# Attention and bit-linear FFN on one core: one transposed key pair in another bank, and ACT's attention program without loops for the least key count

## The chip, the core and the metric

The kernel runs on one core of a Trainium2 chip. Its engines are PE (TensorE: matmuls and transposes), DVE (VectorE), ACT (ScalarE), POOL (GpSimd) and SP (SyncE, which here issues the transfers); they run their own instruction streams and are kept in order by semaphores. The metric is the device time of one execution in microseconds (us), median of several runs.

## The reference, cut to what matters

2048 latents of width 256 attend, with 4 heads of 64, to themselves and to those of 1601 context rows that a mask admits; a feed-forward block with weights rounded to three values follows. Left out: layer norms, the weights' shapes and the set-up of inputs.

```python
q = ln @ W_q
kv = jnp.concatenate([xn @ W_kv, ln @ W_kv], axis=1)
...
qn = rmsnorm(q, q_gamma) * SCALE
kn = rmsnorm(k, k_gamma)
sim = jnp.einsum('bhid,bhjd->bhij', qn, kn)
sim = jnp.where(full_mask[:, None, None, :], sim, neg)
attn = jax.nn.softmax(sim.astype(jnp.float32), axis=-1)
out = jnp.einsum('bhij,bhjd->bhid', attn, v)
x = x + (out @ W_out + b_out)
...
h = bit_linear(layernorm(x), w1)          # 256 -> 1024
h = silu(depthwise_conv1d(h, conv_w, conv_b))
x = x + bit_linear(h, w2)                 # 1024 -> 256
```

## The kernel before

**Stages.** From 0 to 77 us the projections run as a pipeline of turns over pairs of 128-row tiles (latents first, then context): queries, keys and values of each pair are made, normalised, transposed by PE and split into a high half in f16 and a low half, the rest that the high half leaves. From 77 to 356 us is the attention, from 356 to the end the feed-forward block.

**Attention.** The work is cut into 8 units, each 512 queries by one pair of heads. A unit runs over the key tiles in quads of 4 tiles; the number of quads, `nq`, depends on how many context rows the mask admits and is read at run time into a register of each engine. Here it is 5, the least that can occur (`XP // 2 + 1`). For tile j of a quad PE makes the scores (six matmuls of 512 columns, L1561, into one of two score buffers `sc`), ACT takes the exponential (L1200, 128 x 1024, into `prob`, its upper 16 bits read as `probh`), DVE makes the remainder of its rounding (L710, 128 x 1024) and PE adds 24 matmuls of probabilities by values (`values`, L1578 to L1580) into the buffer `heads`, which is banks 4 and 5 of the accumulators. `quad` on PE issues the scores of tiles 2 and 3, the values of 0 and 1, the scores of the next quad's tiles 0 and 1, then the values of 2 and 3.

**Row work.** In units 2 to 7 the work on the rows of the unit two before is woven in: PE transposes and projects them (`heads_t`, `out_project`, `transpose_rows`), DVE divides, adds the residual and takes the statistics, POOL copies rows for the store (L506), and ACT copies the transposed rows (`heads_t`, `rows_t`, L1213). In unit 1 ACT rounds the FFN's weights and copies their transposes (L1195).

**Order.** Nothing is scheduled by a tool: each engine's program is written out by hand in the order in which it runs, and semaphores join them. A wait on a constant stands inside the instruction; a wait on a value that holds `nq` or a loop's index is an instruction of its own, and `sem_inc(s["passed"], 1)` behind it, an instruction too, keeps it apart from the next. ACT's exponential before:

```python
def exponential(n, i, j):
    act.wait_ge(scores_ready[j], n + 1)
    act.sem_inc(s["passed"], 1)
    a_.activation(prob[:, j, :, :], sc[(j + 1) % 2][:, :, :], ACT.Exp, ...)
```

PE has two programs for the attention behind one test, `pe.If(quads + find_largest < XP // 2 + 2)` (L1771): one with constants for the least count, and one with loops. ACT has loops alone: one over the quads of unit 0, one in unit 1, and one over pairs of units (`c`) with a loop over quads in each unit.

**The seam.** The first four quads' keys are ready before the attention begins. The last two key pairs (`nq*2-2` and `nq*2-1`, of the last quad) are transposed while quad 0 runs: `last_keys(0)` on PE (L1513) behind the scores of tile 1, into `pk_late[0]`, which is bank 5, and `last_keys(1)` behind the values of tile 1, into bank 6 (`bx`). On DVE `last_keys(0)` stands between the remainders of tiles 0 and 1: a copy makes the high half (L703, `tensor_copy`), a subtraction the low half (L705); then come the remainder of tile 1, the normalised heads of the last pair (L650) and the rest. As bank 5 belongs to `heads`, PE's first values wait for DVE's subtraction (`kl_ready`). DVE reads a second value (`unsafe`, L319) ahead of this and tests it (L716). SP stages the keys of a next quad into `kst` as soon as the scores of tiles 1 and 3 are done.

**Behind the attention.** ACT goes from the last `rows_t` straight to `center` (L1256), the first step of the convolution in the feed-forward block; DVE adds the other taps (L937, L944).

## Time and profile before

| | before |
|---|---|
| median of 3 runs, us | 452.65 (452.2 to 453.81) |
| profiled execution, us | 451.94 |
| its span, us | 450.1 |
| PE busy | 409.0 us, 91% |
| DVE busy | 385.0 us, 86% |
| ACT busy | 310.6 us, 69% |
| POOL busy | 85.5 us, 19% |
| share of the chain that ended last | PE 48%, DVE 23%, ACT 14%, issue 12% |

Times inside the span are counted from its start. In a timeline a row is one instruction or several alike in a row; the bracket says how long the engine sat idle before it and who ended that wait. In the chain a row is a piece of the path that ended last; "issue" is time in which the engine waited for nothing that the trace shows, and a q behind an engine's name is its sequencer (register, semaphore and branch instructions). L numbers are lines of the kernel before; in the kernel after the same code stands some lines further down.

### The profile page before, as it was taken

To read this page: it belongs to the slowest core of one execution; us is meant where nothing else is said; L and a number is where in the kernel's file an instruction comes from. 1 tells how busy PE (TensorE), PEld (TensorE's weight loads), DVE (VectorE), ACT (ScalarE), POOL (GpSimd) and SP (SyncE) were. 2 spreads that over 40 slices of the span, in tenths; PEclk is the share of its full clock that TensorE was granted. 3 is DMA by queue.
4 is the path that set the end of the run, shared out by engine and by line. 5 is a ranking of instruction groups with operands and counts; after the bars stand their busy time and mean duration, and the time that the engine had idled before them with its cause. 6 is when DMAs were issued, how large, how long until landed. Compare 5 with 4: busy or idle time off the path is not lost.

```text
span 450.1 us, 14422 instructions
## 1 busy us (share of the span) xinstructions
PE 409.0 (91%) x5918; PEld 276.6 (61%) x5918; DVE 385.0 (86%) x615; ACT 310.6 (69%) x360; POOL 85.5 (19%) x119
## 2 busy tenths in 40 slices
PE   2999987699999998999998999998999996899986
PEld 1666654466667665666666665665666653575765
DVE  5489999998977879779879879879879899899995
ACT  2466676557788755766766766756757587999985
POOL 2266544830000120020110001102002010212110
PEclk9999999999999999999999999999999996999999
DMA  7700020611211211111111211201111000000102
GB/s 228 200 1 2 1 71 1 224 40 42 67 36 38 73 36 39 61 37 49 60 38 36 73 36 39 73 25 50 38 36 49 2 2 4 0 25 25 48 25 71
DMA packets 27587, 22.52 MB, mean 50 GB/s; under 512 B 7232, under 2 KB 27268, under 8 KB 27524
## 3 DMA queue, kind: packets, MB, share of 16 engines
q1 hardware_dynamic: 26112, 21.59, 14.9%
q8 instruction: 49, 0.80, 0.8%
q10 hardware_dynamic: 1412, 0.01, 0.2%
q14 instruction: 14, 0.11, 0.1%
HBM read 6.91 MB, written 2.10 MB: 20 GB/s over the span
## 4 chain that ended last, share of the span: by engine, by line
PE 48%; DVE 23%; ACT 14%; issue 12%; DMA 1%; DVEq 1%; ACTq 0%; POOL 0%; POOLq 0%
PE sc L1561 12%; DVE arena L710 9%; PE heads L1578 6%; ACT arena L1200 5%; PE heads L1579 5%; PE heads L1580 5%; PE heads L1387 3%; ACT qq L1278 2%; PE by L1466 2%; PE sc L1667 2%; PE sc L1398 2%; ACT qq L1286 2%; DVE arena L650 1%; ACT kk L1267 1%; ACT kk L1256 1%
## 5 line engine op out<-in xcount | busy, mean ns | idle before, releaser
L1200 ACT ACTIVATE arena<-sc,kb 128x1024 f32<-128x1024 f32 x160 | 169.7, 1113 | 84.1 <-PE sc L1561 84.1
L710 DVE SCALAR_TENSOR_TENSOR arena<-arena 128x1024 bf16<-128x1024 f32 x160 | 193.4, 1240 | 30.1 <-ACT arena L1200 29.5
L1578 PEld LDWEIGHTS heads<-v,arena 128*128 128x128 bf16 x1280 | 117.0, 97 | 48.4 <-issue 26.3
L1578 PE MATMUL heads<-v,arena 128*128 128x65 f16 x1280 | 130.6, 194 | 11.9 <-DVE arena L710 9.6
L1579 PE MATMUL heads<-v,arena 128*128 128x64 f16 x1280 | 129.6, 195 | 0.0
L1580 PE MATMUL heads<-v,arena 128*128 128x65 f16 x1280 | 129.0, 192 | 0.0
L1561 PE MATMUL sc<-qs,kst 64*128 64x512 f16 x960 | 117.9, 378 | 2.5 <-DVE kk L657 1.6
L1579 PEld LDWEIGHTS heads<-v,arena 128*128 128x128 bf16 x1280 | 118.8, 97 | 0.1
L1580 PEld LDWEIGHTS heads<-v,arena 128*128 128x128 bf16 x1280 | 118.8, 99 | 0.0
L1561 PEld LDWEIGHTS sc<-qs,kst 64*128 64x128 f16 x960 | 40.1, 94 | 48.5 <-issue 5.0
L512 POOL TENSOR_SCALAR frs<-fmv 128x2 f32<-128x2 f32 x8 | 6.8, 855 | 156.5 <-DVE fmv L834 156.5
L493 POOL TENSOR_TENSOR ss<-ss,halves 128x16 f32<-128x16 f32 (+1 forms) x10 | 26.5, 2647 | 24.1 <-DVE ss L635 24.1
L1667 PE MATMUL sc<-arena,w1t 128*128 128x512 f16 x88 | 24.2, 401 | 3.8 <-issue 2.6
L506 POOL COPY cbuf<-xs 128x512 f32 x6 | 6.0, 1006 | 95.7 <-DVE xs L800 95.7
L1387 PE MATMUL heads<-arena 128*128 128x256 f32 x80 | 20.9, 408 | 3.0 <-DVE v L642 1.9
L1387 PEld LDWEIGHTS heads<-arena 128*128 128x128 f32 x80 | 15.6, 204 | 6.8 <-issue 3.2
L1398 PE MATMUL sc<-arena 128*128 128x512 f32 (+1 forms) x40 | 16.3, 550 | 0.0
L1149 ACT ACTIVATE kk<-heads 128x512 f16<-128x512 f32 x8 | 4.8, 597 | 16.5 <-PE sc L1412 16.5
L1667 PEld LDWEIGHTS sc<-arena,w1t 128*128 128x128 f16 x88 | 8.1, 101 | 12.9 <-issue 7.0
L1256 ACT ACTIVATE kk<-sc,cb,cw 128x512 f32<-128x512 f32 x17 | 13.0, 785 | 3.1 <-PE sc L1667 3.0
L1724 PE MATMUL by<-w2t,qq 128*128 128x256 f16 x112 | 14.5, 272 | 0.1
L1138 ACT ACTIVATE arena<-sc,lng 128x256 f32<-128x256 f32 x22 | 11.1, 558 | 4.5 <-PE sc L1377 4.5
(213 smaller groups left out, 595.0 us busy)
## 6 DMA issues: line engine op xcount, KB each, us to landing
kst<-kk SPq DMA_DIRECT2D x80, 128.0 KB, 2.0
xs<-in_x SPq DMA_DIRECT2D x8, 256.0 KB, 6.7
qs<-qq SPq DMA_DIRECT2D x16, 128.0 KB, 2.1
out<-cbuf SPq DMA_DIRECT2D x7, 256.0 KB, 2.1
xs<-in_ctx SPq DMA_DIRECT2D x6, 256.0 KB, 7.2
xs<-in_L_ffn_w SPq DMA_DIRECT2D x1, 1024.0 KB, 5.5
cbuf<-in_L_ffn_w SPq DMA_DIRECT2D x1, 1024.0 KB, 8.0
arena<-in_L_xattn_W_kv SPq DMA_DIRECT2D x2, 256.0 KB, 4.7
```

Source lines behind the costliest of these rows:

```text
L493: g.tensor_tensor(f[2], f[0], halves[:, :].rearrange("p (t g) -> p t g", t=2)[:, :, g0:], ALU.pow).then_inc(s["rms_ready"], 1)
L710: e.scalar_tensor_tensor(out=rest[:, j, :, :], in0=prob[:, j, :, :], scalar=SHRINK, in1=probh[:, j, :, :], op0=ALU.mult, op1=ALU.subtract) ...
L1200: a_.activation(prob[:, j, :, :], sc[(j + 1) % 2][:, :, :], ACT.Exp, bias=kb[:, bass.ds(i * QUAD + j, 1)]).then_inc(exp_done[j], 1)
L1256: a_.activation(ct[n % 3][:, j, :], hb[(n * J + j) % 3], ACT.Identity, scale=cw[:, j, 1:2], bias=cb[:, j:j + 1]).then_inc(s["center_ready" ...
L1387: last = t_.matmul(pv[:, t, :, :].rearrange("p h d -> p (h d)"), lnt[par][:, k, t, :], wqkv[:, k, 2 * INNER:3 * INNER], start=(k == 0), st ...
L1398: last = t_.matmul(pqk[par][t][:, c0:2 * INNER], lnt[par][:, k, t, :], wqkv[:, k, c0:2 * INNER], start=(k == 0), stop=(k == KD - 1))
L1561: last = t_.matmul(sc[(j + 1) % 2][:, eh, :], kst[rows, j // 2, j % 2, k_, :], qs[rows, hp, q_, :], start=(r == 0), stop=(r == 2 and not s ...
L1578: t_.matmul(o, hi, row[:, 0:OW], start=first and sub == 0, stop=False, skip_group_check=True)
L1579: t_.matmul(o[:, 0:DH], hi, row[:, OW:VW], start=False, stop=False, skip_group_check=True)
L1580: mm = t_.matmul(o, lo, row[:, 0:OW], start=False, stop=last_tile, skip_group_check=True)
L1667: last = t_.matmul(hb[m % 3], w1t[:, k, j * P:(j + 1) * P], xd[:, k, w, n * FB + 1:n * FB + 1 + FB], start=(q == 0), stop=(q == 3))
L1724: last = t_.matmul(product_bank(n, t), uq[t % 2][:, j * P:(j + 1) * P], w2t[:, j, :], start=(j == 0), stop=(j == J - 1))
```

## The change

- `pk_late[0]` is bank 7 (`by`) instead of bank 5. PE's wait for `kl_ready` ahead of the first values goes, as these no longer share a bank with the transposed keys.
- On PE `last_keys(0)` comes ahead of the scores of tile 1, right behind those of tile 0.
- The high half of that key pair is made by ACT (`last_high`, between its exponentials of tiles 1 and 2 of quad 0) and no longer by DVE; DVE waits for it (`kh_ready`) and subtracts.
- ACT reads the second value too and has two programs as PE has: one with constants and without loops for the least count, and in the Else the looped one.

```diff
-        pk_late = [pk, bank[6].rearrange("p (t g c) -> p t g c", t=2, g=HP)]
+        pk_late = [bank[7].rearrange("p (t g c) -> p t g c", t=2, g=HP), bank[6].rearrange("p (t g c) -> p t g c", t=2, g=HP)]
...
-                e.tensor_copy(slots[:, :, :, 0, :], src).then_inc(s["kc_ready"], 1)
-                dve.wait_ge(s["kc_ready"], i + 1)
+                if i == 0:
+                    dve.wait_ge(s["kh_ready"], n + 1)
+                    dve.sem_inc(s["passed"], 1)
+                else:
+                    e.tensor_copy(slots[:, :, :, 0, :], src).then_inc(s["kc_ready"], 1)
+                    dve.wait_ge(s["kc_ready"], 1)
...
+            first_projections(act, turn, finish)
+            quads = quads_of(act)
+            look = unsafe(act)
+            def settle(value):
+                if not isinstance(value, int):
+                    act.sem_inc(s["passed"], 1)
+            def last_high(nq):
+                act.wait_ge(s["qkt_ready"], nq * 2 - 1)
+                settle(nq)
+                a_.activation(kk[:, :, bass.ds(nq * 4 - 4, 2), 0, :], pk_late[0].rearrange("p t g c -> p g t c"), ACT.Copy).then_inc(s["kh_ready"], 1)
...
             def exponential(n, i, j):
                 act.wait_ge(scores_ready[j], n + 1)
-                act.sem_inc(s["passed"], 1)
+                settle(n)
...
+            with act.If(quads + look < XP // 2 + 2):
+                fixed = XP // 2 + 1
+                evacuate(fixed * 2 - 1, H, 1)
+                square(fixed * 2 - 1, H, 1)
+                act.wait_ge(s["kb_ready"], 1)
+                exponential(0, 0, 0)
+                exponential(0, 0, 1)
+                last_high(fixed)
+                exponential(0, 0, 2)
+                exponential(0, 0, 3)
+                first_two_units(fixed)
+                for b in range(HP * (NCH - 1)):
+                    unit(fixed, b)
+            with act.Else():
+                nq = quads
+                projections_left(act, nq, turn, finish)
+                evacuate(nq * 2 - 1, H, 1)
+                square(nq * 2 - 1, H, 1)
+                last_high(nq)
+                act.wait_ge(s["kb_ready"], 1)
+                exponentials(0, 0)
+                first_two_units(nq)
+                with act.Fori(0, NCH - 1) as c:
+                    for hp in range(HP):
+                        unit(nq, c * HP + hp)
...
                     if first and isinstance(unit, int) and unit == 0:
-                        pe.wait_ge(s["kl_ready"], nq * 2 - 1)
-                        settle()
                         pe.wait_ge(s["vlo_ready"], nq * 2)
...
                     score(0, 0, 0, 0, shifted, True)
-                    pe.wait_ge(s["ql_ready"], XP)
                     pe.wait_ge(s["raw_ready"], nq * 2)
                     settle()
-                    score(0, 0, 0, 1, shifted)
                     if not shifted:
                         last_keys(0)
+                    pe.wait_ge(s["ql_ready"], XP)
+                    score(0, 0, 0, 1, shifted)
```

`first_two_units` and `unit` hold what stood in ACT's program before, with `over(low, high, body)`, which writes the body out for a constant `high` and makes a loop of it otherwise.

PE at the seam, in the instruction order before (`sc<-qs,kst` are scores, `heads<-ident,arena` the transposes of the late keys, `heads<-v,arena` values; ISA is a wait of its own):

```order
L1561 MATMUL sc<-qs,kst 128x512 [waits raw_ready,ql_ready]
L1561 MATMUL sc<-qs,kst 128x512 x5
L1513 MATMUL heads<-ident,arena 128x128 [waits qkn_ready]
L1513 MATMUL heads<-ident,arena 128x128 x3
L1561 MATMUL sc<-qs,kst 128x512 [waits exp_done0,k_staged1]
L1561 MATMUL sc<-qs,kst 128x512 x5
L1561 MATMUL sc<-qs,kst 128x512 [waits exp_done1]
L1561 MATMUL sc<-qs,kst 128x512 x5
L1578 MATMUL heads<-v,arena 128x65 [waits rest_ready0,vlo_ready,kl_ready]
```

And the same place on PE after:

```order
L1561 MATMUL by<-ident,arena 128x128 [waits qkn_ready,raw_ready]
L1561 MATMUL by<-ident,arena 128x128 x3
L1609 MATMUL sc<-qs,kst 128x512 [waits ql_ready]
L1609 MATMUL sc<-qs,kst 128x512 x5
L1609 MATMUL sc<-qs,kst 128x512 [waits exp_done0,k_staged1]
L1609 MATMUL sc<-qs,kst 128x512 x5
L1609 MATMUL sc<-qs,kst 128x512 [waits exp_done1]
L1609 MATMUL sc<-qs,kst 128x512 x5
L1626 MATMUL heads<-v,arena 128x65 [waits rest_ready0,vlo_ready]
```

The transposes stand ahead of tile 1's scores and write `by`, and the first values have lost their wait for `kl_ready`.

ACT's exponentials of unit 0 in the instruction order before, a loop over quads whose waits are instructions of their own (`arena<-sc,kb` is an exponential):

```order
L1219 UNCONDITIONAL_BRANCH [waits kb_ready]
L1219 ISA
L1200 ISA [waits scores_ready0]
L1200 ACTIVATE arena<-sc,kb 128x1024
L1200 ISA [waits scores_ready1]
L1200 ACTIVATE arena<-sc,kb 128x1024
L1200 ISA [waits scores_ready2]
L1200 ACTIVATE arena<-sc,kb 128x1024
L1200 ISA [waits scores_ready3]
L1200 ACTIVATE arena<-sc,kb 128x1024
L1219 REGISTER_ALU
L1219 COMPARE_AND_BRANCH
```

And the beginning of the same stretch on ACT after (`kk<-by` is the high half of the late keys):

```order
L319 TENSOR_LOAD counti [waits limit_ready]
L319 ISA x2
L1274 ISA
L1274 COMPARE_AND_BRANCH
L1134 ACTIVATE arena<-bx 128x256 [waits qkn_ready,proj_ready]
L1134 ACTIVATE arena<-by 128x256
L1149 ACTIVATE arena<-arena 128x2x256 [waits ss_ready,raw_ready]
L1224 ACTIVATE arena<-sc,kb 128x1024 [waits scores_ready0,kb_ready]
L1224 ACTIVATE arena<-sc,kb 128x1024 [waits scores_ready1]
L1207 ACTIVATE kk<-by 128x2x2x128 [waits qkt_ready]
L1224 ACTIVATE arena<-sc,kb 128x1024 [waits scores_ready2]
L1224 ACTIVATE arena<-sc,kb 128x1024 [waits scores_ready3]
```

The waits stand in the exponentials themselves, and the high half lies between the second and the third; the test with its load comes ahead of the last evacuation.

ACT where it leaves the attention, in the instruction order before: the end of the last loop over quads, the copies of the last rows (`arena<-bx`), the end of the loop over `c`, and the first `center` (`kk<-sc,cb,cw`):

```order
L1200 ISA [waits scores_ready3]
L1200 ACTIVATE arena<-sc,kb 128x1024
L1248 REGISTER_ALU
L1248 COMPARE_AND_BRANCH
L1213 ISA [waits xd_ps]
L1213 ACTIVATE arena<-bx 128x4x128
L1213 ISA
L1213 ACTIVATE arena<-bx 128x4x128
L1239 REGISTER_ALU
L1239 COMPARE_AND_BRANCH
L1256 ACTIVATE kk<-sc,cb,cw 128x512 [waits h_ps] x2
```

And ACT after at the end of the straight program, where the Else begins:

```order
L1224 ACTIVATE arena<-sc,kb 128x1024 [waits scores_ready2]
L1224 ACTIVATE arena<-sc,kb 128x1024 [waits scores_ready3]
L1237 ACTIVATE arena<-bx 128x4x128 [waits xd_ps]
L1237 ACTIVATE arena<-bx 128x4x128
L1274 UNCONDITIONAL_BRANCH
L345 COMPARE_AND_BRANCH
L1134 ACTIVATE arena<-bx 128x256 [waits qkn_ready,proj_ready]
```

Behind the last copies ACT now takes a branch over the whole Else, 174 of the 549 rows of its order, to `center`, which stands behind it (L1304).

## Rows read from the trace of the kernel before

**Rows 1.** The page: first line; exponentials (count | busy us, mean ns | idle).

```profile
span 450.1 us, 14422 instructions
...
L1200 ACT ACTIVATE arena<-sc,kb 128x1024 f32<-128x1024 f32 x160 | 169.7, 1113 | 84.1 <-PE sc L1561 84.1
```

**Rows 2.** Stretch of unit 2: length, busy PE, PEld, DVE, ACT, POOL; clock; DMA.

```profile
151.00:185.00 34.00, 32.30 (x613) 22.21 (x609) 29.12 (x38) 22.15 (x23) 4.48 (x4) 1.00 0.14 46
```

**Rows 3.** Waits of PE from 92 to 356 us: total us, times, longest us.

```profile
PE heads L1578 <- DVE arena L710: 8.9, 19, 1.1
PE sc L1561 <- ACT arena L1200: 0.6, 1, 0.6
```

**Rows 4.** Timeline of PE, seam: start us, duration us, instruction, idle before it.

```profile
79.42 0.66 PE L1513 MATMUL heads<-ident,arena 128*128 128x128 f32 x4 [0.71 <-DVE arena L650]
...
83.48 0.20 PE L1578 MATMUL heads<-v,arena 128*128 128x65 f16 x1 [2.01 <-DVE kk L705]
...
84.61 0.20 PE L1578 MATMUL heads<-v,arena 128*128 128x65 f16 x1 [0.22 <-DVE arena L710]
```

**Rows 5.** Timeline of DVE at the seam.

```profile
80.75 1.23 DVE L710 SCALAR_TENSOR_TENSOR arena<-arena 128x1024 bf16<-128x1024 f32 x1 [0.59 <-issue]
81.89 0.68 DVE L703 CAST kk<-heads 128x512 f32 x1
82.73 0.69 DVE L705 TENSOR_TENSOR kk<-heads,kk 128x512 f32 x1 [0.16 <-DVE kk L703]
83.34 1.22 DVE L710 SCALAR_TENSOR_TENSOR arena<-arena 128x1024 bf16<-128x1024 f32 x1
```

**Rows 6.** Timeline of ACT at the seam.

```profile
75.59 0.60 ACT L1149 ACTIVATE kk<-heads 128x512 f16<-128x512 f32 x1 [1.94 <-PE sc L1412]
...
78.20 2.12 ACT L1200 ACTIVATE arena<-sc,kb 128x1024 f32<-128x1024 f32 x2
```

**Rows 7.** Chain of work in a loop of unit 3: start us, us, what.

```profile
200.11 0.77 PE sc L1561 x6
...
201.07 1.12 ACT arena L1200
```

**Rows 8.** Timeline of all engines at the first transposed weights.

```profile
143.28 0.61 PE L1446 MATMUL by<-ident,cbuf 128*128 128x128 f16 x8
...
143.93 1.11 ACT L1195 ACTIVATE w2t<-bx,shifts 128x1024 f16<-128x1024 f16 x1 [0.72 <-PE by L1446]
```

**Rows 9.** Timelines: DVE in units 2 and 3, POOL in unit 2.

```profile
166.89 1.61 DVE L710 SCALAR_TENSOR_TENSOR arena<-arena 128x1024 bf16<-128x1024 f32 x1 [0.62 <-ACT arena L1200]
...
202.22 1.23 DVE L710 SCALAR_TENSOR_TENSOR arena<-arena 128x1024 bf16<-128x1024 f32 x1 [0.62 <-ACT arena L1200]
...
166.82 0.60 POOL L506 COPY cbuf<-xs 128x512 f32 x1
```

**Rows 10.** Chain of work at the end of unit 2.

```profile
181.66 0.46 PE bx L1475 x8
...
182.27 0.06 ACT arena L1213
```

**Rows 11.** Jumps: PE's, by source line (ns min/median/max); DVE's, in the chain.

```profile
L1771 PEldq COMPARE_BRANCH  x2: 91/1768/3445, 76.1 to 373.4; - x2
...
87.89 0.46 issue
```

**Rows 12.** Timeline of ACT behind the attention.

```profile
356.11 1.09 ACT L1213 ACTIVATE arena<-bx 128x512 f16 x2 [0.50 <-PE bx L1475]
357.09 1.45 ACT L1256 ACTIVATE kk<-sc,cb,cw 128x512 f32<-128x512 f32 x2
```

**Rows 13.** Stretches behind the attention (columns as in rows 2).

```profile
357.90:365.37 7.47, 7.47 (x101) 5.37 (x98) 6.58 (x12) 4.76 (x7) 0.00 (x0) 1.00 0.01 2
...
371.50:377.00 5.50, 1.29 (x7) 0.35 (x6) 5.46 (x16) 4.56 (x9) 0.00 (x0) 0.87 0.01 3
377.00:381.50 4.50, 4.50 (x25) 2.30 (x26) 4.46 (x10) 3.40 (x5) 0.00 (x0) 0.50 0.01 4
```

More of the change, by code:

```diff
@@ L1179, in turn, with over @@
                     act.wait_ge(s["scale_ready"], 2)
-            nq = projections(act, turn, finish)
-            evacuate(nq * 2 - 1, H, 1)
-            square(nq * 2 - 1, H, 1)
+            first_projections(act, turn, finish)
[4 more added lines that the diff above has]
+                    act.sem_inc(s["passed"], 1)
+            def over(low, high, body):
+                if isinstance(high, int):
+                    for i in range(low, high):
+                        body(i)
+                else:
+                    with act.Fori(low, high) as i:
+                        body(i)
+            def last_high(nq):
+                act.wait_ge(s["qkt_ready"], nq * 2 - 1)
+                settle(nq)
+                a_.activation(kk[:, :, bass.ds(nq * 4 - 4, 2), 0, :], pk_late[0].rearrange("p t g c -> p g t c"), ACT.Copy).then_inc(s["kh_ready"], 1)
             def weights_rounded(w, half):
@@ L1232, in _, with first_two_units @@
-            for w in range(2):
-                exponential(nq * 2 - 2 + w, nq - 2 + w, 0)
-                exponential(nq * 2 - 2 + w, nq - 2 + w, 1)
-                weights_t(w, 0)
-                exponential(nq * 2 - 2 + w, nq - 2 + w, 2)
-                exponential(nq * 2 - 2 + w, nq - 2 + w, 3)
-                weights_t(w, 1)
-            with act.Fori(0, NCH - 1) as c:
-                for hp in range(HP):
-                    b = c * HP + hp
-                    first = nq * (b + HP)
-                    exponentials(first, 0)
-                    for j in range(QUAD):
-                        exponential(first + 1, 1, j)
-                        if j == 1:
-                            heads_t(b)
-                    with act.Fori(2, nq) as i:
-                        exponentials(first + i, i)
-                    rows_t(b)
+            def first_two_units(nq):
+                over(1, nq, lambda i: exponentials(i, i))
+                exponentials(nq, 0)
+                weights_rounded(0, 0)
+                exponential(nq + 1, 1, 0)
+                exponential(nq + 1, 1, 1)
+                weights_rounded(0, 1)
+                exponential(nq + 1, 1, 2)
+                weights_rounded(1, 0)
+                exponential(nq + 1, 1, 3)
+                weights_rounded(1, 1)
+                over(2, nq - 2, lambda i: exponentials(nq + i, i))
+                for w in range(2):
+                    exponential(nq * 2 - 2 + w, nq - 2 + w, 0)
+                    exponential(nq * 2 - 2 + w, nq - 2 + w, 1)
+                    weights_t(w, 0)
+                    exponential(nq * 2 - 2 + w, nq - 2 + w, 2)
+                    exponential(nq * 2 - 2 + w, nq - 2 + w, 3)
+                    weights_t(w, 1)
@@ new lines, in unit @@
+            def unit(nq, b):
+                first = nq * (b + HP)
+                exponentials(first, 0)
+                for j in range(QUAD):
+                    exponential(first + 1, 1, j)
+                    if j == 1:
+                        heads_t(b)
+                over(2, nq, lambda i: exponentials(first + i, i))
+                rows_t(b)
+            with act.If(quads + look < XP // 2 + 2):
[11 more added lines that the diff above has]
+                    unit(fixed, b)
```

14 lines of the change are left out of this document (removed).

## The prediction

> **What bounds the kernel now.** I began with the page, then the table of stretches, then the list of PE's waits, and went to the timelines and the chain only at the places that these name. The profiled execution took 451.94 us, its span 450.1 [rows 1], so 1.84 us lie around the span; the median of the three runs shown is 452.65, which is 0.71 above the profiled execution. The sum below is made against 451.94 and its difference is then put on the median.
>
> In the attention PE is the bound almost everywhere: in the unit from 151 to 185 it is busy 32.30 of 34.00 us at full clock, against DVE's 29.12 and ACT's 22.15 [rows 2]. So an engine that gets faster there can at most give back what PE waits. From 92 to 356 us that is 8.9 us in 19 waits for DVE's remainders and one of 0.6 for an exponential [rows 3]: 9.5 us is the most that a faster ACT can bring in the whole attention, and no wait is longer than 1.1. Three places matter, then: the seam where the attention begins (76 to 90), the attention's loops, and the place where ACT leaves its attention code, about 356.
>
> **The seam.** Before, values of tile 0 start at 83.48, 2.01 us after PE's last work, and the wait that ends last is DVE's subtraction in bank 5 [rows 4]; the change removes this wait. But the next values, those of tile 1, need DVE's remainder (0,1) and start at 84.61, 0.22 after PE ran dry [rows 4], and that remainder is behind the same subtraction in DVE's order: conversion 81.89, subtraction 82.73, remainder 83.34 to 84.56 [rows 5]. So the values of tile 0 may start at about 82.0, when remainder (0,0) (80.75 and 1.23 long, [rows 5]) is done, and PE then waits for tile 1 all the same. What decides is when DVE can begin the subtraction. DVE loses its conversion of 0.68 and a pause of 0.16 [rows 5] but now waits for ACT. ACT's high half reads 128x512 numbers from a bank and writes f16, as the copy of 0.60 at 75.59 does [rows 6]; it stands behind exponential (0,1). That one needs score 1, which now comes behind the transposes on PE: they still cannot begin before 79.42 (they wait for DVE's normalised heads) and end at 80.08 [rows 4]; score 1, six matmuls in 0.77 [rows 7], ends at about 80.8; the exponential lasts 1.11 [rows 1], to about 82.0; the high half to 82.6; the subtraction starts at about 82.8 instead of 82.73. I take +0.1, between -0.1 (if ACT starts its piece without a pause) and +0.4 (if the two semaphores in a row cost a loop's hop, below, twice over). ACT's second register load and its branch come in front of the last evacuation, the squares and exponential (0,0). DVE's own load and branch at this place held it up for 0.59 [rows 5]; the first exponential, half of the pair of 2.12 at 78.20 [rows 6], is done by 79.3, so 1.4 before DVE takes it at 80.75: nothing, and without this cover 0.59. Behind DVE's subtraction the other remainders and the normalised heads of the last tile are queued, and PE's second set of transposes waits for these; all move by the same 0.1. SP stages the keys of the next quad when score 1 is done, so some 2 us later than before, and PE's first score of that quad waits for them. The transfer stands behind the large weight loads in the same queue, which do not move, so I take nothing for it; if that cover is gone, it is part of the 0.4.
>
> **The loops.** In a loop of ACT the wait is an instruction of its own that computes its value in a register, and `passed` is counted up behind it. From the end of the scores (200.11 + 0.77 = 200.88) to the exponential (201.07) this takes 0.19 us [rows 7]. Where ACT's wait is a constant inside the instruction, the same kind of hand-over, from PE's 143.28 + 0.61 = 143.89 to ACT's 143.93, takes 0.04 [rows 8]. The change turns the first kind into the second: 0.15 per hop. It counts only where PE later waits for the chain that the hop is in:
> - Unit 0, three quads of its loop end in a wait of PE for a remainder: 3 x 0.15 = 0.45.
> - Units 2 to 7 each have one stretch in which DVE's row work lies between remainders, and PE waits at its end. Its first remainder waits 0.62 for the exponential [rows 9], after it DVE is nearly without a pause: 6 x 0.15 = 0.90.
> - In the three even ones of these units a copy on POOL starts at 166.82, 0.07 ahead of the remainder at 166.89, which then takes 1.61; in the odd unit, without it, 1.23 [rows 9]. With the hop 0.15 shorter the remainder is first. Between 0 (the copy slows it all the same) and 3 x 0.38; I take 0.2 each, 0.60, since half of the copy's 0.60 us still falls into it.
> - At the ends of units 2 to 7 ACT's copies of the rows start 0.15 after PE (181.66 + 0.46 = 182.12, to 182.27) [rows 10], then 0.04: 6 x 0.11 = 0.66, in front of an exponential that DVE waits for.
> Sum -2.6; the ends are -0.8 (units 2 to 7 keep their waits because DVE and not the hop is late; about the 0.45 and two more hops remain) and -3.8 (the POOL cases in full, and also the double hops in loops of which I see none in PE's waits).
>
> **ACT's jump.** ACT's straight body ends in a jump over the looped body of the Else, at about 356.1, between the last rows copy and the first `center`. Nothing like it is in ACT's trace. The two nearest rows: PE's own branch over its Else took 3445 ns at 373.4 [rows 11], a short forward jump of DVE 0.46 [rows 11]. I take 2.8, nearer to the first, since a large piece of the program is jumped over, as there (here 174 of the 549 rows of ACT's order), but less than on PE. The Trainium skill (Runtime: NRT & Kernel Launch, Instruction fetch mechanics) says that a taken branch whose target lies outside the two pages at hand waits for a fetch; by that rule, the trace agrees for PE's branch, and it speaks against this part of the change.
> What is late then? The last rows copies start at 356.11, and `center`, which the branch now stands ahead of, at 357.09 [rows 12]. If the branch is taken as soon as the copies are issued, the first 0.98 of it cost nothing. Behind that, `center` is late, and with it DVE's taps; from 357.90 to the residual addition at 365.37 DVE is busy 6.58 of 7.47 us [rows 13], so its pauses take up another 0.89. What is over 1.87 is paid: 0.93 for 2.8, rounded to 0.95; between 0 and 1.6 (at 3.45).
>
> **Sum.** -2.6 + 0.1 + 0.95 = -1.55: 451.94 becomes 450.4, and 452.65 becomes 451.1.
>
> **The rivals.**
> B. ACT's jump is hidden: its target is near enough, or the slack takes it. -2.6 + 0.1 = -2.5, 450.15 on the median. For it: the 1.87 us of room [rows 12, 13] and the short jump's 0.46. Against it: PE's 3.445. 
> C. The hops don't reach PE: the waits at the ends of the row work are DVE's own work, and 0.15 less at its start is taken by a pause further on. -0.8 + 0.1 + 0.95 = +0.25: 452.9. For it: DVE is busy 29.12 of 34 us [rows 2], and what it loses in pauses is small. Against it: the 0.62 pause ahead of that work, which holds the hop [rows 9].
> D, slower: ACT's jump leaves PE without work long enough for the clock to fall. This has happened once: from 371.5 to 377 PE was busy 1.29 of 5.50 us, and from 377 to 381.5 the granted clock was 0.50 [rows 13], the lower of its two levels, 1.2 GHz; 4.5 us of PE work at half speed is 2.25 us lost. Its place is the first block behind the attention; it decides if the jump takes its full 3.45 or more, so that PE idles about 4 us. With C's hops: -0.8 + 0.1 + 1.6 + 2.25 = +3.15: 455.8.
> That the straight path isn't taken is out: 160 exponentials [rows 1] are 8 units of 5 quads of 4, the least count, and PE takes its own straight path on the same condition already.
>
> **How the numbers follow.** A 0.5, B 0.2, C 0.2, D 0.1. About 0.3%, 1.36 us, is what a measurement of this kernel tells from no change. A's 451.1 lies just over that under 452.65 (451.29), and its unknowns move it by a microsecond to either side, so I put 0.31 of its 0.5 on faster, 0.17 on the same, 0.02 on slower. B is faster (0.19 of 0.2), C the same (0.18 of 0.2, the rest slower), D slower (0.1). Together faster 0.50, same 0.36, slower 0.14. The range: low end, B with the hops' sum at -3.8 less a few tenths, 449.6; high end, C with the jump at 1.6 and the seam at +0.4, -0.8 + 0.4 + 1.6 = +1.2, rounded down to leave out half of it, 453.2.
>
> **What would show it.** In the profile after: the values of tile 0 near 82.0 and those of tile 1 within 0.4 of 84.61, with DVE's subtraction behind ACT's piece; exponentials 0.04 behind their scores where it is 0.19 now; PE's waits for remainders down from 8.9 by about 2; the slow remainders of 1.61 in even units near 1.4; ACT idle for some 2.8 us before `center`, `center` late by 1.8 against the rows copy and the residual addition by about 0.95; a granted clock still full until PE's own branch. The prediction is wrong if PE's waits in the attention stay as long as they are, if ACT goes on at once at 356 or stays away over 3.5 us, or if the seam moves by more than half a microsecond.

## The result and the profile after

The changed kernel takes 451.15 us (median; 449.25 to 451.88), the kernel before 452.64 beside it. The ratio is 0.9962, 95% interval [0.9952, 0.9971]: 1.7 us faster by the ratio, 1.5 by the medians. The forecast was 451.1. Its parts came out less well than their sum, and most of this section and the next is about that.

The first line of the page after, the clock granted in 40 slices, the exponentials (as in [rows 1]) and POOL's copy of rows:

```profile
span 449.2 us, 14047 instructions
...
PEclk9999999899999999999999999999999996999999
...
L1224 ACT ACTIVATE arena<-sc,kb 128x1024 f32<-128x1024 f32 x160 | 170.0, 1114 | 80.9 <-PE sc L1609 80.7
...
L506 POOL COPY cbuf<-xs 128x512 f32 x6 | 9.2, 1538 | 96.5 <-DVE xs L804 96.5
```

Two slices of the clock are below full. The one near the end was there before; the one around 80 us is new. PE's waits in the attention from 92 to 356 us, to set beside [rows 3]:

```profile
PE heads L1626 <- DVE arena L714: 7.4, 16, 1.1
PE sc L1609 <- ACT arena L1224: 0.6, 1, 0.6
```

They fell by 1.5 us only. The window is not cut at the same work, though. A better measure is where a given piece of work starts. The table reads four points from the timelines of each run: PE's first scores, DVE's remainder (0,0), its first remainder of quad 2, its last one; and the end of the span. The changed kernel: 77.74, 81.35, 97.12, 354.82, 449.23; the kernel before: 77.15, 80.75, 95.67, 355.78, 450.13.

| kernel | first scores at | seam: remainder (0,0) to quad 2 | quad 2 to last remainder | last remainder to end | median, us | ratio to before |
|---|---|---|---|---|---|---|
| before | 77.15 | 14.92 | 260.11 | 94.35 | 452.64 | |
| changed | 77.74 | 15.77 | 257.70 | 94.41 | 451.15 | 0.9962 [0.9952, 0.9971] |
| seam_only | 77.50 | 16.02 | 260.11 | 94.16 | 453.86 | 1.0020 [1.0009, 1.0030] |
| straight_only | 78.64 | 14.74 | 257.65 | 94.91 | 450.31 | 0.9947 [0.9933, 0.9962] |
| filler | 76.78 | 14.85 | 257.71 | 94.57 | 450.76 | 0.9947 [0.9928, 0.9967] |
| score_first | 77.65 | 14.45 | 257.64 | 94.17 | 450.20 | 0.9951 [0.9933, 0.9968] |
| keys_first | 78.29 | 14.86 | 257.66 | 95.14 | 450.77 | 0.9948 [0.9930, 0.9966] |
| no_else | 77.72 | 15.77 | 257.64 | 94.04 | 451.02 | 0.9957 [0.9943, 0.9970] |
| tails | 78.17 | 15.77 | 257.66 | 93.41 | 450.23 | 0.9938 [0.9919, 0.9958] |
| half_hop | 78.05 | 15.95 | 258.93 | 95.11 | 452.41 | 1.0001 [0.9990, 1.0011] |
| all_three | 78.15 | 14.45 | 257.70 | 94.60 | 450.65 | 0.9944 [0.9922, 0.9966] |
| score_tails | 78.14 | 15.29 | 257.68 | 93.50 | 450.14 | 0.9945 [0.9923, 0.9966] |
| best | 78.66 | 15.58 | 257.64 | 93.59 | 449.45 | 0.9928 [0.9911, 0.9945] |
| best_keys | 77.32 | 14.45 | 257.65 | 93.33 | 448.37 | 0.9906 [0.9890, 0.9922] |

A ratio is against runs of the kernel before on the same chip. The first column varies by 1.9 us though the runs change next to nothing ahead of it, and the fourth by 1.0 among the six kernels with the same code there (changed, *straight_only*, *filler*, *score_first*, *keys_first*, *half_hop*: 94.17 to 95.14); a single execution says little about these. The third repeats to 0.07 us among all kernels with the straight program except *half_hop*, whose waits differ: it is a sharp instrument. Between before and after the attention gains 260.11 - 257.70 = 2.41 us, the seam loses 15.77 - 14.92 = 0.85.

**The seam after.** PE's timeline, which answers to [rows 4]:

```profile
77.74 0.82 PE L1609 MATMUL sc<-qs,kst 64*128 64x512 f16 x6 [1.59 <-DVE kk L657]
80.10 1.09 PE L1561 MATMUL by<-ident,arena 128*128 128x128 f32 x4 [1.54 <-DVE arena L650]
81.12 2.39 PE L1609 MATMUL sc<-qs,kst 64*128 64x512 f16 x12
...
86.48 0.20 PE L1626 MATMUL heads<-v,arena 128*128 128x65 f16 x1 [1.02 <-DVE arena L714]
...
91.05 0.21 PE L1626 MATMUL heads<-v,arena 128*128 128x65 f16 x1 [0.80 <-DVE arena L714]
```

The transposes take 1.09 us, not 0.66, and the next scores are as slow. The stretches of this time (length, busy PE, PEld, DVE, ACT, POOL; clock; DMA share and GB/s) say why:

```profile
80.00:82.00 2.00, 1.90 (x10) 1.05 (x12) 1.38 (x3) 0.10 (x1) 1.16 (x1) 0.50 0.85 244
82.00:84.00 2.00, 1.71 (x12) 0.51 (x10) 0.57 (x1) 1.37 (x2) 1.85 (x4) 0.74 1.05 380
```

The granted clock is 0.50, the lower of its two levels (1.2 GHz). PE had idled 1.59 us, worked 0.82 on the scores of tile 0 alone, and idled 1.54. Before, it did the scores of both tiles in between, idled only 0.71 [rows 4] and kept its clock. On ACT and DVE the delay goes on:

```profile
82.63 1.11 ACT L1224 ACTIVATE arena<-sc,kb 128x1024 f32<-128x1024 f32 x1 [2.53 <-PE sc L1609]
83.64 0.59 ACT L1207 ACTIVATE kk<-by 128x512 f16<-128x512 f32 x1
```

```profile
81.35 1.23 DVE L714 SCALAR_TENSOR_TENSOR arena<-arena 128x1024 bf16<-128x1024 f32 x1 [0.59 <-issue]
84.60 0.69 DVE L709 TENSOR_TENSOR kk<-by,kk 128x512 f32 x1 [2.02 <-ACT kk L1207]
85.21 1.22 DVE L714 SCALAR_TENSOR_TENSOR arena<-arena 128x1024 bf16<-128x1024 f32 x1
```

DVE now waits 2.02 us for the high half where it spent 0.84 on the copy and its pause [rows 5].

### The profile page after: what moved, and what is told of

Its sections match the earlier page's. It is cut to its first block, busy times and chain, and to the rows that moved or that the text cites. A ratio compares the mean times of both kernels' runs of the same rounds, so it can differ in the third digit from the quotient of the medians.

```text
span 449.2 us, 14047 instructions
## 1 busy us (share of the span) xinstructions
PE 410.3 (91%) x5918; PEld 277.1 (62%) x5918; DVE 383.3 (85%) x614; ACT 311.5 (69%) x361; POOL 87.5 (19%) x119
## 4 chain that ended last, share of the span: by engine, by line
PE 48%; DVE 24%; ACT 17%; issue 10%; DMA 1%; DVEq 1%; POOL 0%; ACTq 0%; POOLq 0%
PE sc L1609 12%; DVE arena L714 9%; PE heads L1626 6%; ACT arena L1224 6%; PE heads L1627 5%; PE heads L1628 4%; PE heads L1435 3%; ACT qq L1326 2%; PE by L1514 2%; PE sc L1446 2%; PE sc L1713 2%; ACT qq L1334 2%; DVE arena L650 1%; ACT kk L1304 1%; ACT arena L1237 1%
## 5 line engine op out<-in xcount | busy, mean ns | idle before, releaser
L506 POOL COPY cbuf<-xs 128x512 f32 x6 | 9.2, 1538 | 96.5 <-DVE xs L804 96.5
L1304 ACT ACTIVATE kk<-sc,cb,cw 128x512 f32<-128x512 f32 x17 | 13.0, 785 | 4.9 <-PE sc L1713 4.7
L1425 PE MATMUL sc<-ident,arena 128*128 128x128 f32 x44 | 7.5, 300 | 7.8 <-DVE arena L627 7.8
```

Of the source, the lines that this page charges most:

```text
L1304: a_.activation(ct[n % 3][:, j, :], hb[(n * J + j) % 3], ACT.Identity, scale=cw[:, j, 1:2], bias=cb[:, j:j + 1]).then_inc(s["center_ready" ...
```

## The experiments

The names are those of the table.

**The two halves apart.** *seam_only* keeps the new seam and puts ACT's loops back; *straight_only* keeps ACT's straight program and puts the old seam back.

```diff
-            with act.If(quads + look < XP // 2 + 2):
...
+            exponential(0, 0, 0)
+            exponential(0, 0, 1)
+            last_high(nq)
...
+            with act.Fori(0, NCH - 1) as c:
```

Expected:

> The seam of the changed kernel (bank 7, transposes ahead of the scores of tile 1, high half by ACT between its exponentials 1 and 2), with ACT's attention in loops as before. Theory (the seam costs 0.85 us, as the two traces show from remainder (0,0) to quad 2, since PE falls to half clock there): granted clock 0.5 around 80 to 82 us, about 0.85 over the kernel before, 453.5. Rival (the seam costs 0.1 as forecast, and what the traces show is spread from one execution to the next): granted clock stays full, 452.7.

Measured: 1.0020, 0.9 to 1.1 us over the kernel before, seam 16.02, attention 260.11 as before. Its stretches:

```profile
78.00:80.00 2.00, 0.47 (x5) 0.18 (x2) 1.23 (x4) 1.57 (x2) 0.00 (x0) 0.68 0.21 24
80.00:82.00 2.00, 2.00 (x10) 0.96 (x12) 1.38 (x3) 0.00 (x0) 1.41 (x1) 0.50 0.93 289
```

For *straight_only* the same, the other way round:

```diff
-        pk_late = [bank[7].rearrange("p (t g c) -> p t g c", t=2, g=HP), ...]
+        pk_late = [pk, ...]
...
-                last_high(fixed)
```

> ACT's straight program alone, with the seam as before (bank 5, scores of tile 1 first, both halves of the late keys on DVE). Theory (the straight program brings 2.4 in the attention, gives 0.55 back at its jump; the seam costs 0.85): 0.85 under the changed kernel, 450.3, with the granted clock full at the seam. Rival (the seam costs 0.1): 451.05.

Measured: 0.9947, 450.31. Its stretches at the seam, at full clock:

```profile
80.00:82.00 2.00, 1.40 (x14) 0.63 (x10) 1.53 (x4) 2.00 (x3) 0.26 (x1) 1.00 0.54 115
82.00:84.00 2.00, 0.97 (x10) 0.29 (x6) 1.75 (x2) 1.65 (x3) 1.92 (x3) 1.00 1.01 325
```

So the change is two edits of opposite sign: the straight program alone makes the kernel faster and the new seam alone makes it slower, and neither interval holds 1. The straight program is ahead of the whole change by 0.84 us of median, with intervals that overlap; the third and second columns of the table say it more sharply. The seam also comes out 0.18 better than before with the old order and the straight program (14.74 against 14.92), because the hop of quad 1 is in it: DVE waits 0.61 us for an exponential there before and 0.44 here.

**The clock or the order?** *filler* keeps the new order and fills PE's pause.

```diff
                     if not shifted:
+                        for _ in range(6):
+                            t_.matmul(bank[5], kst[0:DH, 0, 0, 0, :], qs[0:DH, 0, 0, :], start=True, stop=True)
                         last_keys(0)
```

> The changed kernel with six matmuls more on PE, behind the scores of tile 0 and ahead of the late transposes, into bank 5, where nothing is kept at that time; their result is overwritten. They fill the pause of 1.54 us in which PE waits for the normalised heads. Theory (the forecast of the seam missed because the granted clock falls to half behind that pause): the clock stays full from 80 to 84 us, the transposes take 0.66 instead of 1.09 and the scores of tile 1 0.82 instead of 1.46, and the kernel is some 0.7 under the changed one, 450.4. Rival (the order on PE and ACT costs it, whatever the clock): no change, 451.15.

Measured: the seam is 14.85 instead of 15.77, the median 450.76. PE's timeline and the stretches:

```profile
77.53 1.47 PE L1670 MATMUL heads<-qs,kst 64*128 64x512 f16 x6
79.05 0.66 PE L1561 MATMUL by<-ident,arena 128*128 128x128 f32 x4
79.64 1.47 PE L1609 MATMUL sc<-qs,kst 64*128 64x512 f16 x12
81.68 0.82 PE L1609 MATMUL sc<-qs,kst 64*128 64x512 f16 x6 [0.57 <-ACT arena L1224]
```

```profile
80.00:82.00 2.00, 1.43 (x16) 0.50 (x12) 1.23 (x1) 1.49 (x3) 1.92 (x3) 1.00 0.99 335
82.00:84.00 2.00, 1.34 (x30) 0.79 (x25) 1.52 (x2) 2.00 (x3) 1.86 (x3) 1.00 1.07 419
```

With work that computes nothing in the pause, the transposes take 0.66 again and the order of the change costs 14.85 - 14.74 = 0.11 against the seam of before: the +0.1 of the forecast. DVE's subtraction starts 2.08 us after remainder (0,0) (82.47 against 80.39), 1.98 before [rows 5]. The cause of the miss is the clock, and this execution shows it. The median moved by less than the seam's 0.92 (0.39), and the intervals of the two ratios overlap, so the total times alone would not show it.

**The order as before, the rest kept.** *score_first* issues the scores of tile 1 ahead of the transposes.

```diff
                     score(0, 0, 0, 0, shifted, True)
+                    pe.wait_ge(s["ql_ready"], XP)
                     pe.wait_ge(s["raw_ready"], nq * 2)
                     settle()
+                    score(0, 0, 0, 1, shifted)
                     if not shifted:
                         last_keys(0)
-                    pe.wait_ge(s["ql_ready"], XP)
-                    score(0, 0, 0, 1, shifted)
```

> The changed kernel, but on PE the scores of tile 1 again ahead of the late transposes, as before. Theory (it is the order on PE that costs: behind it score 1, exponential (0,1), ACT's high half and DVE's subtraction are all late): the high half is ready by about 81, before DVE has finished remainder (0,0), so the subtraction starts right behind it, DVE's 0.84 of copy and pause are gained, and the seam is some 0.7 better than in the kernel before: 449.6. Rival (something else at the seam bounds it, PE's second transposes or the staged keys): 450.3, no better than with the seam of before.

Measured: 450.20. DVE subtracts right behind remainder (0,0), as expected, but the seam gained 0.47 on before, not 0.7, and only 0.29 on *straight_only* (14.45 against 14.74). DVE's next two remainders:

```profile
83.00 1.56 DVE L714 SCALAR_TENSOR_TENSOR arena<-arena 128x1024 bf16<-128x1024 f32 x1
...
85.84 1.41 DVE L714 SCALAR_TENSOR_TENSOR arena<-arena 128x1024 bf16<-128x1024 f32 x1
```

Remainder (0,1) starts 0.85 us earlier than in *straight_only* (1.74 after remainder (0,0) instead of 2.59), but the two take 1.56 and 1.41 where they took 1.21 each, with POOL busy beside them in both runs, and the fourth remainder is only 0.30 earlier (7.34 instead of 7.64). On PE something is late too:

```profile
79.92 0.66 PE L1561 MATMUL by<-ident,arena 128*128 128x128 f32 x4 [0.61 <-DVE arena L650]
...
87.53 1.47 PE L1609 MATMUL sc<-qs,kst 64*128 64x512 f16 x12 [0.90 <-DMA kst<-kk]
```

The scores of quad 1 wait 0.90 us for the staged keys, behind the weights in SP's queue. Whether this wait costs anything is the next question. *keys_first* issues the weights behind those keys:

```diff
             for i in range(1, XP // 2):
                 stage_keys(0, i, i)
+                if i == 1:
+                    sp.dma_start(w1raw..., ...)
+                    sp.dma_start(w2raw..., ...)
```

> The kernel with the scores of tile 1 ahead of the transposes (the third run), and SP issues the two large weight loads behind the staging of quad 1's keys instead of ahead of it. Theory (in that run the scores of quad 1 wait 0.90 us for the staged keys, which stand behind the weights in SP's queue, and this ate what DVE had gained): the wait goes, the scores of quad 1 start at about 86.6, and it gains some 0.5 over that run, 449.7. Rival (DVE's remainders bound quad 1 anyway): 450.2, no change to that run.

Measured: 450.77, no gain. The wait for the keys is gone, but in the profiled execution the clock fell there, and the seam took 14.86:

```profile
86.00:88.00 2.00, 1.57 (x19) 0.89 (x17) 2.00 (x3) 0.00 (x0) 1.83 (x3) 0.88 1.05 366
88.00:90.00 2.00, 2.00 (x12) 0.55 (x9) 1.86 (x4) 1.11 (x1) 2.00 (x3) 0.50 1.07 427
```

The same seam took 14.45 in *all_three* and *best_keys*, where the clock held, and that is what it took in *score_first* with the wait. So where the clock holds, the 0.90 us cost nothing, and the rival is right: DVE bounds this stretch, idle for 0.73 of the 14.45 us in all three. Why the clock fell in one of the three and not in the others stays open.

**The jump.** *no_else* leaves the looped program out of ACT's Else.

```diff
-            with act.Else():
-                nq = quads
-                ...
```

> The changed kernel without ACT's looped program in the Else (left out: key counts over the least), so that the jump at the end of the straight program goes nowhere far. Theory (the jump holds ACT up for 2.4 us, of which DVE's and ACT's pauses hide all but 0.55): center follows the rows copy at once, and the time is 0.55 under the changed kernel, 450.6. Rival (the jump is hidden altogether, the 0.55 is regained later in DVE's pauses of the feed-forward block): 451.15, no change.

Measured: 451.02, 0.13 under the changed kernel, too little to tell from no change. ACT's timeline in the changed kernel, and below it in *no_else*:

```profile
355.20 1.09 ACT L1237 ACTIVATE arena<-bx 128x512 f16<-128x512 f16 x2 [0.55 <-PE bx L1523]
357.66 1.45 ACT L1304 ACTIVATE kk<-sc,cb,cw 128x512 f32<-128x512 f32 x2 [1.37 <-PE sc L1713]
```

```profile
355.11 1.09 ACT L1237 ACTIVATE arena<-bx 128x512 f16<-128x512 f16 x2 [0.55 <-PE bx L1510]
356.09 1.54 ACT L1291 ACTIVATE kk<-sc,cb,cw 128x512 f32<-128x512 f32 x2
```

From copy to `center` it is 2.46 us with the jump and 0.98 without: 1.48 late, though the profile puts the pause down to PE. PE's first products were done at 356.03, 1.63 us before `center` starts. DVE's residual addition shows what is left of it, first in the changed kernel, then in *no_else*:

```profile
364.96 0.68 DVE L826 TENSOR_TENSOR xs<-sc,xs 128x512 f32<-128x512 f32 x1
```

```profile
364.49 0.69 DVE L826 TENSOR_TENSOR xs<-sc,xs 128x512 f32<-128x512 f32 x1
```

364.96 - 355.20 = 9.76 against 364.49 - 355.11 = 9.38: 0.38 us late. *tails* writes the rest of the feed-forward block into both branches on ACT and PE, so that no far jump comes before the end:

```diff
+            def last_part():
+                center(0, 0)
+                ...
             with act.If(quads + look < XP // 2 + 2):
                 ...
+                last_part()
             with act.Else():
                 ...
+                last_part()
```

> The changed kernel with the rest of the feed-forward block written into both branches on ACT and on PE, so that each engine's far jump comes at its end instead of at 356 (ACT) and 373 us (PE). Theory (ACT's jump costs 0.35 net; PE's jump holds it up 3.5 us, leaves it idle 2.1 and lets its clock fall to half for some 6 us, part of which is hidden by DVE, which is busy all that time): 1 to 1.5 under the changed kernel, 449.8. Rival (the jump is only moved: at the end nothing hides it): 452 or more.

Measured: 450.23, 0.9 under the changed kernel, just short of the 1 to 1.5 that the theory said, with intervals that overlap a little. The stretch that PE's jump falls in, in the changed kernel and then in *tails*:

```profile
371.00:379.00 8.00, 4.28 (x17) 1.60 (x16) 7.97 (x23) 5.85 (x10) 0.00 (x0) 0.63 0.02 4
```

```profile
371.00:379.00 8.00, 3.93 (x24) 1.55 (x23) 7.97 (x23) 7.01 (x14) 0.00 (x0) 1.00 0.00 0
```

DVE is busy all the time in both; besides the jump, what differs is PE's clock. That the jump makes the clock fall is not shown: in *score_tails* and *all_three*, with the same code here, it was 0.50 all the same, from 375 to 377 us in the first and from 379 to 381 in the second.

**The hop.** *half_hop* keeps the straight program and only counts `passed` up again behind the waits of the exponentials and of the late high half.

```diff
             def settle(value):
-                if not isinstance(value, int):
-                    act.sem_inc(s["passed"], 1)
+                act.sem_inc(s["passed"], 1)
```

> The changed kernel, with `passed` counted up again behind each wait of ACT's exponentials in the straight program, so that only the register's part of the hop is taken away: from scores to exponential about 0.13 us, between the 0.19 of the loops and the 0.04 of the straight program. Theory (the gain in the attention is the hop, and in the even units also which of DVE and POOL comes first): the hop is 0.06 shorter than in the loops, the copy on POOL still starts ahead of DVE's remainder, so that one keeps its 1.61 us in units 2, 4 and 6, and a unit gains some 0.1 over the loops where the changed kernel gains 0.27 to 0.38; 1.6 over the changed kernel, 452.7. Rival (the loops' own instructions cost it, the branch and the registers at a quad's end, not the hop): the full gain stays, 451.15.

Measured: 452.41, attention 258.93, 1.18 us under before and 1.23 over the changed kernel. The chain at the same exponential of unit 3 as in [rows 7], in the changed kernel and then in *half_hop*:

```profile
200.79 0.77 PE sc L1609 x6
201.56 0.02 issue
201.58 1.12 ACT arena L1224
```

```profile
201.74 0.77 PE sc L1608 x6
...
202.62 1.13 ACT arena L1223
```

From the scores' end to the exponential it takes 0.02 us in the changed kernel, 202.62 - 202.51 = 0.11 here, 0.19 in the loops. And which of DVE and POOL comes first, as in [rows 9], DVE above and POOL below, first in the changed kernel:

```profile
167.78 1.23 DVE L714 SCALAR_TENSOR_TENSOR arena<-arena 128x1024 bf16<-128x1024 f32 x1 [0.51 <-ACT arena L1224]
...
167.81 1.66 POOL L506 COPY cbuf<-xs 128x512 f32 x1
```

Then in *half_hop*:

```profile
168.62 1.63 DVE L714 SCALAR_TENSOR_TENSOR arena<-arena 128x1024 bf16<-128x1024 f32 x1 [0.60 <-ACT arena L1223]
...
168.56 0.61 POOL L506 COPY cbuf<-xs 128x512 f32 x1
```

In the changed kernel DVE is ahead by 0.03 us, takes 1.23 and the copy 1.66; in *half_hop* the copy is ahead by 0.06, takes 0.61, and DVE 1.63, in all three even units. With the exponentials' hop cut by 0.08 instead of 0.17 the attention gains 1.18 of 2.41. This is more than the theory's 0.1 a unit, and the reason is in the edit: the copies of the rows at the ends of units 2 to 7 have no `passed`, so their hop stays as short here as in the changed kernel (PE's transposes end at 183.88 and the copy starts at 183.90, where it took 0.15 before [rows 10]). Units 2 to 7 gain 0.15 to 0.20 each, a little less than the 0.13 of the copies and the 0.08 together. The rival as it was put, that the loops' own instructions cost the whole gain, is out: there are none in this run, and half the gain is lost. Whether a small part of it is theirs is not shown.

**Versions beyond both.** *all_three* joins *score_first*, *keys_first* and *tails*; *score_tails* leaves the weight loads where they were; *best* adds 19 matmuls into a free bank to the latter, in PE's pauses between 370 and 378 us; *best_keys* is *best* with the weight loads behind the keys of quad 1.

```diff
+            def idle_work(count):
+                for _ in range(count):
+                    t_.matmul(bank[4], w1t[:, 0, 0:P], xd[:, 0, 0, 1:1 + FB], start=True, stop=True)
...
+                idle_work(3)
                 hidden(0, 7)
+                idle_work(6)
                 hidden(1, 0)
```

> Scores of tile 1 ahead of the transposes, weight loads behind quad 1's keys, and the rest of the feed-forward block in both branches, together. If the gains add up: 451.15 less 0.95 (the third run), 0.5 (keys) and 1.3 (no jump): 448.4. If the seam's gain is lost again to the staged keys: 448.9.

> Scores of tile 1 ahead of the late transposes and the rest of the feed-forward block in both branches, with the weight loads where they were. If the two gains add up: 450.2 (the third run) less 0.9 (what the rest in both branches brought to the changed kernel): 449.3. If the feed-forward block's time is set by where the clock falls, not by the jumps: within half a microsecond of 450.2.

> The same, with 19 matmuls more on PE into bank 4, which holds nothing then, in the pauses of PE between 370 and 378 us, where DVE's taps are the bound and the granted clock falls in some executions. Theory (that fall costs up to 1.5 us and makes the spread from one execution to the next): the clock stays full from 371 to 390 us in the profile, the time from the last remainder to the end is 93.4, and the median is a microsecond under the run without them, 448.4, with a smaller spread. Rival (DVE hides the slow clock): no change, 449.3.

> The run with 19 matmuls more in the feed-forward block's pauses, with the two weight loads behind the staging of quad 1's keys as well. In the run without that the scores of quad 1 waited 0.79 us for the keys and then ran at half clock (0.53 from 88 to 90 us), so that the seam took 15.57 us from remainder (0,0) to quad 2, against 14.45 where the clock held. Theory (the late keys let the clock fall): 14.5 for the seam, 93.6 for the rest, one microsecond under the run without it, 448.5. Rival (PE waits for DVE there and its clock falls all the same, as in the run with the keys first alone): no change, 449.45.

Measured: 450.65 (448.14 to 452.38), 450.14 (447.88 to 453.02), 449.45 (448.61 to 450.96) and 448.37 (448.22 to 449.56). The gains did not add up in the first two: they fall short of the sums by 2.2 and 0.8 us, with spreads of 4 and 5 us. In *score_tails* the clock fell at the scores of quad 1, 0.50 from 88 to 90 us, and its seam took 15.29 where *score_first* with the same code there took 14.45. The third, *best*, keeps its clock behind the attention, but in the profiled execution not at the seam, and misses its 448.4 by one microsecond:

```profile
88.00:90.00 2.00, 1.57 (x8) 0.59 (x10) 1.86 (x4) 0.07 (x1) 2.00 (x3) 0.53 0.04 13
```

Its six executions fall in two groups: three with a mean granted clock of 1.0 took 448.61 to 448.80, three at 0.996 took 450.11 to 450.96. The fourth keeps the clock in both places, and came out at what was expected (448.5). That the earlier keys are what holds the clock at the seam is not shown: with the late keys it held in *score_first* and fell in *score_tails* and *best*, with the early ones it held in *all_three* and *best_keys* and fell in *keys_first*. Its stretches, to set beside those of the changed kernel and of *tails* above:

```profile
84.00:90.00 6.00, 4.09 (x73) 2.79 (x74) 5.86 (x8) 2.12 (x2) 5.75 (x6) 1.00 1.01 355
371.00:379.00 8.00, 7.70 (x77) 4.36 (x78) 7.96 (x20) 7.46 (x13) 0.00 (x0) 1.00 0.01 2
379.00:390.00 11.00, 9.48 (x67) 5.52 (x65) 10.93 (x18) 10.71 (x14) 2.85 (x9) 1.00 0.00 0
```

It is 0.9 percent faster than the kernel before (0.9906); the changed one is at 0.9962.

## Why the prediction was right, and where it was not

**The sum.** -2.6 + 0.1 + 0.95 was forecast. In the same order the profiled executions show -2.41 from quad 2 on, +0.85, and a residual addition that is 0.55 later after the last remainder (364.96 - 354.82 = 10.14 against 365.37 - 355.78 = 9.59): -1.0 in all, against -1.55. The medians moved by 1.5. The half microsecond between is not accounted for: in these two executions the part behind the residual addition is 0.49 shorter, but the first scores come 0.59 later, and both vary by about as much and more from run to run. So the seam was missed by +0.75, the jump by -0.4 and the loops by +0.2, which do not cancel, and that the median of 451.15 lies at the forecast's 451.1 is in part luck.

**The seam: wrong, and the step that failed is the duration of PE's work.** The forecast had the transposes begin at 79.42 and last 0.66, the scores 0.77, at full clock, and took +0.1, at most +0.4. They took 1.09 and 1.46 (81.12 to 82.58, half of the group of 2.39 and a faster rest), and the seam +0.85, over the half microsecond that the prediction itself named as a sign of being wrong. The prediction looked for a fall of the clock behind ACT's jump (rival D) and did not look at the new pause of 1.54 us that moving the scores of tile 1 makes between two pieces of PE's work. *filler* confirms both halves: with the clock held the order costs 0.11, and by the mechanism that was forecast, a subtraction 0.1 later.

That nothing is gained there because the next values wait for DVE held: the values of tile 0 start right behind the scores, and PE then waits 1.02 us for tile 1. But the values of tile 0 could not start near 82.0, 1.25 us after remainder (0,0). In PE's order the scores of tile 3 stand ahead of them, and these wait for the exponential of tile 1, which the prediction itself ends at about 82.0. In *filler*, at full clock, those scores wait 0.57 us and the values start 82.43 - 80.39 = 2.04 after remainder (0,0).

**The loops: right in kind and nearly in size.** The hop fell from 0.19 to 0.02, not 0.04, so 0.17 each. The third column splits by the first remainder of each unit: the odd units 3, 5 and 7 gain 0.29, 0.27 and 0.32, the even ones 2, 4 and 6 0.38, 0.38 and 0.37, together 2.01; forecast was 0.9 + 0.6 + 0.66 = 2.16. The other 0.40 lies in units 0 and 1, where 0.45 was forecast. An odd unit's gain is about the hop of one exponential, 0.17, and that of the copies of the rows, 0.13. The excess of the even ones over the odd, some 0.08 each or 0.25 in all, is the term of DVE and POOL, put at 0.60: mis-sized. The remainder does gain its 0.38, but the copy now runs on beside DVE's next instructions, and these pay most of it back. DVE behind the remainder in the changed kernel:

```profile
168.92 1.02 DVE L844 TENSOR_SCALAR arena<-xs,fmv,frs 128x256 f32 x2
169.87 1.21 DVE L714 SCALAR_TENSOR_TENSOR arena<-arena 128x1024 bf16<-128x1024 f32 x1
```

And in *half_hop*, where the copy is over by then:

```profile
170.18 0.72 DVE L844 TENSOR_SCALAR arena<-xs,fmv,frs 128x256 f32 x2
170.82 1.21 DVE L714 SCALAR_TENSOR_TENSOR arena<-arena 128x1024 bf16<-128x1024 f32 x1
```

The two short instructions take 169.87 - 168.92 = 0.95 instead of 0.64, so of 0.38 only 0.07 is left. That the order of the two turns over was right: the copy is ahead by 0.07 before and by 0.06 in *half_hop*, and behind by 0.03 in the changed kernel. Rival C, hops that don't reach PE, is out.

**The jump: right in kind, too large.** ACT goes on 2.45 us after its branch, where 2.8 was put in, and the room behind it took up about 2, where 1.87 was put in. `center` is held up by 1.48 us, not 1.8, and the residual addition by 0.38 to 0.55, not 0.95. The other runs agree: counted from the last remainder, the addition comes after 9.75 or 9.76 us in the six with the straight program and no far jump of ACT at this place, and after 10.13 to 10.38 in the six with it. Against *no_else* the median shows 0.13.
**Rival D** named the right mechanism, a clock that falls behind an idle PE, at the wrong place: behind ACT's jump the clock stays full until PE's own branch.

**The range.** Its low end does not follow from its own terms: -3.8 + 0.1 gives 448.95, and 449.6 leaves off 0.65 of that, more than a few tenths.

## What to carry to other kernels

Where an engine keeps the others fed, a wait on a constant inside the instruction is worth 0.17 us over a loop's computed wait, and it pays where another engine's chain starts with it; count those chains, not the instructions. Before moving PE work across a wait, look at the pauses that the move leaves on PE: a new pause of 1.5 us next to another one cost more through the clock than the removed wait could give, and empty matmuls in it gave that back in the profiled execution. Before a wait is removed from one engine, look whether it bounds anything: the 0.90 us that PE waited for the staged keys cost nothing, as DVE was the bound there. When two edits go in together, time them apart: here one was worth 2.4 us and the other cost 1.1 by the medians of the runs that have them alone.

## What was not expected of the hardware

A pause of PE of 1.54 us, after one of 1.59 and 0.82 us of work, was followed by half the clock in all five profiles with it (changed, seam_only, no_else, tails, half_hop), while a pause of 0.6 to 0.7 there, after the scores of both tiles, was followed by full clock in all eight that have it (before, and the seven runs with those scores first). Even so the same code does not always end alike. At the scores of quad 1, some 8 us further on, the clock fell in three of those eight: in *keys_first*, but not in *all_three* and *best_keys*, which have the same seam, and in *score_tails* and *best*, but not in *score_first*.

DVE and POOL do not share the slowdown evenly: of a DVE remainder and a POOL copy that start within 0.07 us of each other, the first keeps its time (1.23 us for the remainder, 0.60 for the copy) and the second is held up, DVE to 1.63 or POOL to 1.66. The Trainium skill (GPSIMD Engine Reference, Key points) says that the two share their interfaces to the memory, and that DVE instructions with two inputs there contend; the trace agrees, with 1.63 against 1.23 for DVE and 1.66 against 0.60 for POOL.
